# Attention with two score units in flight, values in even and odd copies, and the causal bias as products on TensorE

### Which function is being tuned?

```python
q, k, v = heads(x @ Wq.T + bq), heads(x @ Wk.T + bk), heads(x @ Wv.T + bv)
masked = jnp.where(causal[None], key_scores[:, None, :], -jnp.inf)
_, top_k_idx = jax.lax.top_k(masked, k_val)            # k_val = min(64, T) = 48
top_k_idx = jnp.minimum(top_k_idx, pos[None, :, None])
sparse_k, sparse_v = k[bi, hi, gi], v[bi, hi, gi]      # gi = top_k_idx
logits = jnp.einsum('bhtd,bhtkd->bhtk', q, sparse_k) * scale
out = jnp.einsum('bhtk,bhtkd->bhtd', jax.nn.softmax(logits, axis=-1), sparse_v)
return out @ Wo.T + bo
```

### What was edited?

- The bias is split into two fp32r parts (high and low) by GpSimd at the start. Each unit's bank first gets two products of the identity with these parts, and the 96 score products add to it. VectorE reads maximum and shift straight from PSUM.
- The values are kept in two copies, one with zeros in the odd heads and one with zeros in the even heads, with two buffers for rounds. Each pair of heads takes two products with the values that add up in PSUM, 64 to a unit instead of 32, each half as wide. ScalarE then moves the result out with the bias of the values; VectorE's selection goes.
- The order: scores are computed two units ahead, between the transposes and the products with the values of the current unit. The side work stands behind these products, whole tiles and projections at a time; the values of a round are made at the end of the round before (those of round 0 before the first unit), and banks 6 and 7 are divided among the side work in another way. VectorE shifts unit n+1 before the sums of unit n.
- GpSimd also zeroes the values' buffers at the start.

The places of the side work's waits, and the buffers' declarations, are left out of the diff.

```diff
@@ -340,6 +346,7 @@
             g.memset(xf_s[:, 0, :], 0.0).then_inc(S["zero_set"], 1)
             g.memset(half[:], -0.5).then_inc(S["pool_set"], 1)
             g.memset(one8[:], 1.0).then_inc(S["fill_set"], 1)
+            g.memset(v[:], 0.0).then_inc(S["v_zeroed"], 1)
...
+            g.tensor_scalar(ident_r[:], ident[:], 1.0, 0.0, ALU.mult, ALU.add).then_inc(S["bias_low"], 1)
             for t, (at, w) in enumerate(zip(STARTS, WIDTHS)):
-                g.tensor_copy(attn_bias[:, at:at + QUAD * w].rearrange("p (b k) -> p b k", k=w),
-                              bias3[:, t:t + 1, 0:w].broadcast_to([P, QUAD, w])).then_inc(S["bias_set"], 1)
+                high = bias_parts[:, 0, at:at + QUAD * w].rearrange("p (b k) -> p b k", k=w)
+                low = bias_parts[:, 1, at:at + QUAD * w].rearrange("p (b k) -> p b k", k=w)
+                whole = bias3[:, t:t + 1, 0:w].broadcast_to([P, QUAD, w])
+                g.tensor_scalar(high, whole, 1.0, 0.0, ALU.mult, ALU.add).then_inc(S["bias_set"], 1)
+                pool.wait_ge(S["bias_set"], t + 1)
+                g.tensor_tensor(low, whole, high.bitcast(F32), ALU.subtract).then_inc(S["bias_low"], 1)
             head_root(0)
...
             def values(i, n):
                 act.wait_ge(S["v_mm"], 2 * i + n + 1)
-                s.copy(v[:, 2 * n:2 * n + 2, :].rearrange("p b c -> p (b c)"), ps[:, SIDE_BANK["V"][n], :])\
-                    .then_inc(S["v_put"], 1)
+                act.wait_ge(S["v_zeroed"], 1)
+                reach(act, S["av"], UNITS * (i - 1))
+                for c in range(PAIR):
+                    s.copy(v[:, i % 2, c, 2 * n:2 * n + 2, :].rearrange("p b (r a d) -> p (b r) a d", a=PAIR, d=HS)[:, :, c],
+                           side("V", n, 2 * D).rearrange("p (r a d) -> p r a d", a=PAIR, d=HS)[:, :, c])\
+                        .then_inc(S["v_put"], 1)
...
+            def heads_out(n):
+
+                i, u = divmod(n, UNITS)
+                k, g = divmod(u, 2)
+                act.wait_ge(S["av"], n + 1)
+                reach(act, S["wo_mm"], R_TILES * (i - 1))
+                o2 = ps[:, 4:6, :].rearrange("p e (a x) -> p (e a) x", a=2)
+                for dst, at_q, n_q in (
+                        (o_t[:, i % 2, k, 0, 4 * IMG_TOK * g:4 * IMG_TOK * (g + 1)], 0, IMG_TOK),
+                        (o_t[:, i % 2, k, 1 + g, :], IMG_TOK, TXT_TOK)):
+                    s.activation(dst.rearrange("p (b q) -> p b q", b=QUAD), o2[:, :, at_q:at_q + n_q], ACT.Identity,
+                                 bias=vcols[:, 10 + k:11 + k]).then_inc(S["o_put"], 1)
...
                 xn_tile(0, n)
             for k in range(KD):
                 queries(0, k)
-            for k in range(KD):
                 keys(0, k)
+            values(0, 0)
+            values(0, 1)
             exps(0)
             for i in range(ROUNDS):
                 before, after = i > 0, i + 1 < ROUNDS
                 for u in range(UNITS):
                     n = UNITS * i + u
-                    if u == 0:
-                        values(i, 0)
-                        values(i, 1)
+                    if n + 1 < UNITS * ROUNDS:
+                        exps(n + 1)
+                    put(n)
+                    heads_out(n)
+                    if after and u == 0:
+                        for m in range(R_TILES):
+                            xn_tile(i + 1, m)
                     if i > 1 and u == 1:
                         router_exp(i - 2)
-                    if after and u == 1:
-                        xn_tile(i + 1, 0)
-                        xn_tile(i + 1, 1)
-                    if u < 3:
-                        exps(n + 1)
+                    if after and u in (1, 2):
+                        queries(i + 1, u - 1)
+                        keys(i + 1, u - 1)
                     if after and u == 3:
-                        keys(i + 1, 0)
-                    put(n)
-                    if after and u == 1:
-                        xn_tile(i + 1, 2)
-                    if after and u == 2:
-                        queries(i + 1, 0)
-                        queries(i + 1, 1)
-                    if after and u == 3:
-                        keys(i + 1, 1)
-                        exps(n + 1)
+                        values(i + 1, 0)
+                        values(i + 1, 1)
                     if before and u == 3:
                         for m in range(R_TILES):
                             ffn_input(i - 1, m)
...
             def shift(n):
@@ -761,13 +789,11 @@
                 b = n % 2
                 reach(dve, S["probs"], THIRDS * (n - 1))
                 dve.wait_ge(S["scores"], n + 1)
-                e.tensor_tensor(lg[:, b], ps[:, b, 0:ROW], attn_bias[:], ALU.add).then_inc(S["logits"], 1)
-                dve.wait_ge(S["logits"], n + 1)
                 for t in range(THIRDS):
-                    ch.ends(e.reduce_max(mx[:, b, t], third(lg, n, t), AX.X))
+                    ch.ends(e.reduce_max(mx[:, b, t], third(ps, n, t), AX.X))
                 ch.settled()
                 for t, w in enumerate(WIDTHS):
-                    e.tensor_tensor(third(lg, n, t), third(lg, n, t),
+                    e.tensor_tensor(third(lg, n, t), third(ps, n, t),
                                     mx[:, b, t].unsqueeze(2).broadcast_to([P, QUAD, w]), ALU.subtract)\
                         .then_inc(S["shifted"], 1)
 
@@ -780,33 +806,11 @@
                 ch.settled()
                 e.reciprocal(rs[:, b], sm[:, b]).then_inc(S["recip"], 1)
 
-            def select(n):
-
-                if n < 0:
-                    return
-                i, u = divmod(n, UNITS)
-                k, g = divmod(u, 2)
-                dve.wait_ge(S["av"], n + 1)
-                reach(dve, S["wo_mm"], R_TILES * (i - 1))
-                o2 = ps[:, 4:6, :].rearrange("p e (a x) -> p (e a) x", a=2)[:, :, 0:2 * SEQ]\
-                    .rearrange("p b (a q) -> p b a q", a=2)
-                odd = o_odd[:, n % 2].rearrange("p (b q) -> p b q", b=QUAD)
-                reach(dve, S["o_put"], 2 * (n - 1))
-                ch.ends(e.tensor_scalar(odd, o2[:, :, 1, :], parity[:, 1:2], vcols[:, 10 + k:11 + k],
-                                        ALU.mult, ALU.add))
-                ch.settled()
-                for dst, at_q, n_q in (
-                        (o_t[:, i % 2, k, 0, 4 * IMG_TOK * g:4 * IMG_TOK * (g + 1)], 0, IMG_TOK),
-                        (o_t[:, i % 2, k, 1 + g, :], IMG_TOK, TXT_TOK)):
-                    e.scalar_tensor_tensor(
-                        dst.rearrange("p (b q) -> p b q", b=QUAD), o2[:, :, 0, at_q:at_q + n_q], parity[:, 0:1],
-                        odd[:, :, at_q:at_q + n_q], ALU.mult, ALU.add).then_inc(S["o_put"], 1)
-
             def residual(i, n):
                 dve.wait_ge(S["hb_ready"], R_TILES * (i + 1))
-                dve.wait_ge(S["wo_mm"], R_TILES * i + n + 1)
+                dve.wait_ge(S["wo_mm"], R_TILES * i + IN_BANK[n])
                 h_n = h[:, R_TILES * i + n, :]
-                e.tensor_tensor(h_n, ps[:, SIDE_BANK["W"][n], 0:D], h_n, ALU.add).then_inc(S["h_new"], 1)
+                e.tensor_tensor(h_n, side("W", n, D), h_n, ALU.add).then_inc(S["h_new"], 1)
 
             def tail_spread(i):
...
@@ -875,34 +879,29 @@
             embed(1, ROUNDS)
             ch.settled()
             e.memset(ones[:], 1.0).then_inc(S["tok_done"], 1)
-            dve.wait_ge(S["bias_set"], THIRDS)
             shift(0)
+            spread(1, "ve_ready")
             for i in range(ROUNDS):
                 before, after = i > 0, i + 1 < ROUNDS
                 for u in range(UNITS):
                     n = UNITS * i + u
-                    if after and u == 1:
+                    if n + 1 < UNITS * ROUNDS:
+                        shift(n + 1)
+                    denominators(n)
+                    if after and u == 0:
                         head_normalise(i + 1)
-                    denominators(n)
+                    if i > 1 and u == 1:
+                        router_logits(i - 2)
                     if before and u == 2:
-                        residual(i - 1, 1)
-                    select(n - 1)
+                        for m in range(R_TILES):
+                            residual(i - 1, m)
+                        tail_spread(i - 1)
+                    if i > 1 and u == 2:
+                        choose(i - 2)
                     if before and u == 3:
                         tail_normalise(i - 1)
-                    if n + 1 < UNITS * ROUNDS:
-                        shift(n + 1)
-                    if after and u == 0:
-                        spread(i + 1, "ve_ready")
-                    if i > 1 and u == 0:
-                        router_logits(i - 2)
-                    if i > 1 and u == 1:
-                        choose(i - 2)
-                    if before and u == 1:
-                        residual(i - 1, 0)
-                    if before and u == 2:
```

(162 more changed lines are left out.)

45 lines of the change are left out of this document (20 added, 25 removed).

### What did one profiled run look like?

One profiled execution on the slowest core, in us unless ns is written; L12 is line 12 of the kernel. 1 busy time (PEld: TensorE's weight loads), 2 busy tenths in 40 slices (PEclk: granted clock), 3 DMA queues, 4 the chain that ended last, 5 costly groups with the idle time before them and its releaser, 6 DMA issues.

```text
span 502.8 us, 13580 instructions
## 1 busy us (share of the span) xinstructions
PE 431.4 (86%) x4490; PEld 368.6 (73%) x4491; DVE 285.4 (57%) x771; ACT 158.7 (32%) x346; POOL 260.3 (52%) x279
## 2 busy tenths in 40 slices
PE   3787577877887687997999999999999999999980
PEld 2555446565575465996899899998989999999970
DVE  5457747757748567753655544455554544555582
ACT  0124142413422213331233333333333333333320
POOL 2215424413502433779989989968874650001772
PEclk9799798979978698997999999999999999999995
DMA  8766100000100016333546536545463211111443
GB/s 264 255 211 240 37 3 3 10 26 3 35 11 4 32 58 205 117 116 106 166 133 237 176 136 232 185 136 167 145 241 126 83 42 41 42 42 40 127 130 121
DMA packets 33157, 56.36 MB, mean 112 GB/s; under 512 B 4384, under 2 KB 24352, under 8 KB 33120
## 3 DMA queue, kind: packets, MB, share of 16 engines
q0 software_dynamic: 9664, 33.82, 20.3%
q1 hardware_dynamic: 17536, 17.37, 10.8%
q10 hardware_dynamic: 5920, 4.65, 2.9%
HBM read 41.41 MB, written 14.42 MB: 111 GB/s over the span
## 4 chain that ended last, share of the span: by engine, by line
PE 50%; POOL 5%; issue 4%; DVE 2%; DMA 2%; ACT 0%; DVEq 0%
PE ps L1334 41%; PE ps L1363 6%; POOL rows L474 5%; PE ps L1325 2%; DMA raw<-ys,slot_i 1%; DVE h L1022 1%; DMA rows<-xf,slot_i 0%; DVE h_lo L993 0%; DMA xs<-rows 0%; PE ps L1202 0%; PE ps L1181 0%; POOL raw L500 0%; DVE bn L743 0%; PE ps L1193 0%; POOL rstd L391 0%
## 5 line engine op out<-in xcount | busy, mean ns | idle before, releaser
L1334 PE MATMUL ps<-ring,h_hi 128*128 (+1 forms) x672 | 131.5, 289 | 0.5 <-DVE h_lo L993 0.5
L1334 PE MATMUL ps<-ring,x_hi 128*128 (+1 forms) x344 | 120.4, 411 | 2.7 <-issue 2.7
L1334 PEld LDWEIGHTS ps<-ring,h_hi 128*128 128x128 f32 x672 | 107.8, 192 | 0.9 <-issue 0.9
L370 POOL TENSOR_TENSOR ring<-raw,ring 128x1024 fp32r<-128x1024 f32 x40 | 95.5, 2388 | 3.0
L1334 PE MATMUL ps<-ring,h_lo 128*128 (+1 forms) x336 | 95.4, 284 | 0.0
L630 ACT CAST h_hi<-ps 128x512 fp32r<-128x512 f32 x84 | 45.2, 590 | 120.5 <-PE ps L1363 120.4
L1334 PEld LDWEIGHTS ps<-ring,x_hi 128*128 128x128 f32 x344 | 65.7, 191 | 16.7 <-issue 3.0
L985 DVE TENSOR_TENSOR hp<-ps,b1s 128x512 f32<-128x512 f32 x86 | 58.6, 690 | 30.4 <-ACT hg L639 20.4
L1334 PE MATMUL ps<-ring,x_lo 128*128 (+1 forms) x172 | 68.4, 398 | 0.0
L1334 PEld LDWEIGHTS ps<-ring,h_lo 128*128 128x128 f32 x336 | 64.5, 192 | 0.0
L993 DVE TENSOR_TENSOR h_lo<-ps,h_hi 128x512 fp32r<-128x512 f32 x84 | 54.0, 684 | 16.0 <-ACT h_hi L630 15.9
(11 more groups left out here) (134 smaller groups left out, 554.2 us busy)
## 6 DMA issues: line engine op xcount, KB each, us to landing
raw<-in_exp_w POOLq DMA_DIRECT2D x16, 1024.0 KB, 6.1
raw<-in_shared_w POOLq DMA_DIRECT2D x4, 1024.0 KB, 5.9
b1s<-in_exp_b POOLq DMA_DIRECT2D x8, 512.0 KB, 6.7
rows<-xf_s ACTq DMA_DIRECT2D x1, 3968.0 KB, 13.2
xs<-rows SPq DMA_DIRECT2D x31, 128.0 KB, 2.1
ys<-y SPq DMA_DIRECT2D x31, 128.0 KB, 1.7
px<-in_patches SPq DMA_DIRECT2D x4, 384.0 KB, 6.3
own<-xf SPq DMA_DIRECT2D x4, 384.0 KB, 3.3
```

Of the source, the lines that this page charges most:

```text
L370: g.tensor_tensor(dst(SPLIT), piece, dst(0).bitcast(F32), ALU.subtract).then_inc(S["w_lo"], 1)
L1334: ins = t_.matmul(dst, x_part[:, k, :], w_part, start=(k, c) == (0, 0), stop=(k, c) == (chunks - 1, 2))
```

### How long did it take before?

| | before |
|---|---|
| time, median of 3 runs | 504.48 us (500.14 to 504.74) |
| profiled execution, its own time | 505.65 us |
| its span | 502.8 us, granted TensorE clock 0.935 |
| TensorE busy (products) | 431.4 us, 86% |
| VectorE busy | 285.4 us, 57% |
| ScalarE busy | 158.7 us, 32% |
| GpSimd busy | 260.3 us, 52% |

### What happened to the run time?

The edit cost 0.69% of the run time.

| | before | after |
|---|---|---|
| time, median of 20 runs each | 506.64 us (500.14 to 510.65) | 507.27 us (504.28 to 512.91) |
| ratio after to before | | 1.0069, 95% interval 1.0039 to 1.0100 |
| profiled execution, its own time | 505.65 us | 508.89 us |
| its span, granted TensorE clock | 502.8 us, 0.935 | 506.8 us, 0.923 |
| TensorE busy | 431.4 us | 445.4 us |

The ratio of 1.0069, a loss of 0.7%, leaves out runs in which the core was disturbed; the medians of all 20 runs, in the first row, have a ratio of only 1.0012. In two later sessions the kernel before took 506.94 us (median of 25 runs) and 507.23 us (17 runs). So the forecast gain is not there by either measure, but whether the change loses 0.7% or nearly nothing is not settled.

A forecast was written before the change was run, and what follows sets the result against it. The attention stage, about 44 to 178 us, was taken to be held by TensorE's order of work. The terms -17.3 + 9.4 + 3.8 + 2 = -2.1 us gave 502 us, range 490 to 511.

The forecast's parts named there:

- The products with the values no longer wait for ScalarE's copy: Attention stage, TensorE: scores placed between transposes and value products remove the wait for copied probabilities, 17.3 us, 1.1 a unit.
- The bias products: Attention stage, TensorE: 32 added products of 384 columns with the identity, about 0.29 us each, 9.4 us in all.
- The second half of the products with the values: Attention stage, TensorE: 512 more, half-width value products; 1024 take 13.5 us against 9.7, so 3.8 us more.
- The start: First attention unit: first exponential waits on ScalarE behind copies of round 0's values (products 4.9 us); net cost 2 us.
- VectorE stands idle 24.2 us waiting for scores: Attention stage, VectorE: losing the bias addition (8.8 us) and having lighter selection buys little, as it already idled 24.2 us.
- a ring of scores, shift, multiplication and transposes: Attention stage: transposes' 4.8 us wait for GpSimd grows 0.8 us a unit, about 515 us; slower by over 1%: chance 0.23.

### Why was the prediction wrong?

The forecast was 502 us, 2.1 us faster, with a range of 490 to 511 us. The measured 507.27 us lie inside it, but the forecast gain did not come: the ratio to the kernel before is 1.0069 (1.0039 to 1.0100), or 1.0012 between the two medians. The range is 21 us wide, so that the time lies in it says little for the sum.

**Main cause.** The new order of scores and values gains what was expected of it, about 17 us. The kernel is still not faster, because other work now stands in places where it holds up the softmax of the unit that TensorE needs next, and because TensorE has more work. TensorE's transposes wait for the probabilities that GpSimd multiplies; this wait was 4.8 us before, the sum left it there, and it became 13.9 us. Of the 9.1 us added, 7.6 go away at their places in the timeline with two moves: the router's choice, which stands on VectorE ahead of the softmax sums of a round's last unit (5.0 us), and the copies of round 0's values, which stand on ScalarE ahead of the first exponential (2.6 us). With the choice alone moved behind those sums the kernel took 500.57 us, 0.9855 of before (0.9784 to 0.9927); with the first exponential alone put ahead of the copies it took 502.80 us, 0.9896 (0.9855 to 0.9937). Either move alone turns the change into a gain. TensorE's added work is the other part: in the attention stage its busy time rose by 11.7 us. Without the bias products the ratio was 0.9974 (0.9936 to 1.0013), without the odd copy's products 0.9939 (0.9893 to 0.9986), and this last interval overlaps those of both moves. So the runs show that the two lists cost the gain; they do not rank them above the added work.

Point by point:

- *The products with the values no longer wait for ScalarE's copy, -17.3 us.* Right. The wait fell to 1.2 us, and with the scores put back behind these products the kernel took 529.8 us, 17.5 us (+-4.2) more than the changed one. That the two numbers are so close is partly luck: the wait came back as 11.2 us only, and 4.8 us were added to the wait before the transposes.
- *The bias products cost 9.4 us.* Nearly right as busy time, 11.2 us: 0.35 us each and not 0.29. Leaving them out gave back 4.8 us (+-2.5) only; why not more is open.
- *The second half of the products with the values costs 3.8 us.* Too small. They were busy 15.1 us against 9.7, 5.4 us more, and 6.0 us of idle time for issue stand before them (the kernel before had 5.2 us of it before its scores). Leaving out the odd half gave 6.6 us (+-2.8).
- *The start costs 2 us net.* Too small. From the last root of the embedding to the first transposes it takes 14.93 us against 11.86, 3.1 us more. Putting the first exponential ahead of the copies in the changed kernel shortened the wait of the first transposes by 2.6 us and the time by 8.8 us (+-2.6); putting it behind them in the kernel before made the wait 2.4 us longer and cost 2.7 us (0.9 to 4.6). Why the changed kernel gains more than the wait is open.
- *VectorE stands idle 24.2 us waiting for scores, so its lighter work buys little; its new order has no term.* This is the step that failed: the sum leaves the transposes' wait at 4.8 us, and it became 13.9 us. Of the 9.1 us more, 2.7 belong to the start, which has a term; the other 6.4 us have none. The step counts how long VectorE is idle, and not what stands in its list in which order. VectorE became still idler (it waited 44.3 us for scores before the maximum), and yet TensorE waited for it. This is the stretch in the changed kernel's timeline of VectorE that shows it (start, busy time, work):

```profile
133.73 0.17 DVE L775 TENSOR_SCALAR ve<-mv 128x3 f32<-128x3 f32 x1
133.81 0.17 DVE L844 TENSOR_REDUCE g_red<-g_exp 128x3 f32<-128x24 f32 x1
...
135.95 0.27 DVE L859 TENSOR_TENSOR pick<-numbers,g_idf 128x24 f32<-128x24 f32 x2
136.31 0.69 DVE L793 TENSOR_REDUCE mx<-ps 128x4 f32<-128x64 f32 x3
...
137.64 0.66 DVE L805 TENSOR_REDUCE sm<-lg 128x4 f32<-128x64 f32 x3
```

  The scores for that maximum were ready at 133.7 us (their 96 products begin at 132.64 us and take 1.09 us). The choice runs from 133.81 to 136.2 us in front of it, though its result is needed only by the routing tables after the attention. Behind the maximum and the shift come the sums (137.64 us), whose reciprocals GpSimd needs for the probabilities that TensorE waits for until 140.00 us.

- *It would be slower if a ring of scores, shift, multiplication and transposes closed in each unit.* The wait that this rival names did grow, by 9.1 us, more than half of what it asked for. But a ring in each unit is not the reason: at ten of sixteen units the transposes wait for nothing, and moving the choice, which is no part of that ring, took 5.0 us off two of the waits. At one place the ring did close. The transposes at 86.25 us waited 2.06 us, behind a chain that begins with the transposes before them (80.46 us): scores until 82.65 us, VectorE's maximum and shift of the next unit from 82.76, only then the sums (84.08), and GpSimd's multiplication (85.08). That VectorE shifts the next unit ahead of these sums is part of the change, and no run undid it.

The sizes do not add up as they stand. The order's gain of 17.5 us and the loss of 3.5 us leave 21.0 us of costs; removing single costs gave 4.8, 6.6, 8.8 and 10.8 us, 31 us in all. A part of the excess may lie in what they are measured against: with 1.0012 for the changed kernel in place of 1.0069 each of the four is 2.9 us smaller, 19.5 us in all. The attention stage in single traces points the same way: without the odd copy's products, with the early exponential and with the choice moved it was 1.6, 4.0 and 7.1 us shorter, and not 6.6, 8.8 and 10.8. Besides, when one wait goes, another grows (2.9 us of it when the odd products were left out), and the granted clock of the stage differs between the traces (0.80 to 0.88). Nor is the measured loss the sum of the measured terms: -16.1 us for the wait that went, +11.2, +5.4, +3.1 and +6.4 make +10.0 us. Other work must have become shorter by several us; the 64 products that make the values, with the same shapes, were busy 15.0 us against 19.7. How much the clock takes of each is not settled, and no run combined two of these moves.

### What carries over to other kernels?

When work moves to another place in an engine's list, do not ask whether that engine has idle time, but what stands directly behind the moved work and who waits for it; side work belongs behind the step that feeds the busiest engine. What a new order removes can be read from the profile roughly (17.3 us of wait forecast; undoing the order cost 17.5 us, of which 10.0 us were that wait), but the same order must be followed through every other engine's list, and through the first unit, where nothing is in flight yet. After such a change, look at the few longest waits by their place in the timeline, not at their sum: here four places held 13.2 of 13.9 us.

### What did the hardware show that was not expected?

**A tiny VectorE instruction can take as long as GpSimd's large one.** In the kernel with the choice moved, the timeline of GpSimd and VectorE has these rows:

```profile
138.10 2.36 POOL L377 TENSOR_TENSOR ring<-raw,ring 128x1024 fp32r<-128x1024 f32 x1
...
138.29 2.19 DVE L852 TENSOR_TENSOR g_red<-g_max 128x3 f32<-128x3 f32 x1
```

The addition of 128x3 elements takes 2.19 us and ends with GpSimd's subtraction; in the changed kernel, with GpSimd idle, the same line takes 0.14 us. The kernel before paid this in the softmax: the three subtractions of a unit's shift, with both operands in SBUF, took 2.18 and 2.39 us in two units in which GpSimd added the output bias, and 0.69 or 0.70 us nearly everywhere else. In the changed kernel one operand is in PSUM, and they take 0.69 us in every unit, also at 46.40 us, beside GpSimd's addition of the output bias (46.05 to 48.19 us); the line's busy time fell from 14.6 to 11.0 us. The Trainium skill's page "GPSIMD Engine Reference", section "Specifications", says that GpSimd's SBUF interfaces are shared with VectorE, with contention for VectorE instructions with two SBUF inputs; the trace agrees, with 2.19 against 0.14 us.

**The same idle gap is followed by the lower TensorE clock in some traces at once, in others later.** The first transposes after the 3.5 us wait at the start, in the kernel with the scores put back behind the values and in the one without the odd products:

```profile
51.20 1.53 PE L1234 MATMUL ps<-ident,pr 128*112 128x128 f32 x6 [3.49 <-POOL pr L439]
```

```profile
48.86 1.53 PE L1234 MATMUL ps<-ident,pr 128*112 128x128 f32 x6 [3.48 <-POOL pr L439]
```

They take 1.53 us, against 0.87 behind a wait of 0.86 us with the early exponential. But in the changed kernel itself they took 0.92 us behind 3.49 us, and in the kernel before with the late exponential 0.87 us behind 3.26 us. From 48 to 64 us the granted clock was 0.58 and 0.57 in the two traces shown and 0.57 in the kernel before with the late exponential, so most of the stretch ran at the lower of the two levels, 1.2 and not 2.4 GHz. The changed kernel's own trace has 0.79 there, and so has the kernel before, whose wait was 0.83 us; with the early exponential it was 0.89. So the gap does not cost the same in every run, and what fixes its price is not shown. The Trainium skill's page "TensorE: Matmul & The Clock Gate", section "Part 1: The HAM clock gate", says that the throttled state is the default and that activity releases it; these rows agree in so far as no trace with the long wait has a higher clock there than the two with the short one.
